# Maxima of three attention cores taken by a selecting product, with a new order of work on every engine

### What does this kernel compute?

```python
x = x + rmsnorm(attn(layernorm(x)) @ w_proj) * norm_w      # causal, rope, 4 key heads for 16 query heads
x = x + xattn(layernorm(x), ctx)                           # q and k with bias, rms norm and weight; 16 heads; output bias
h = layernorm(x)
x = x + sum_e combine[e] * (silu(h @ Wg[e].T) * (h @ Wu[e].T)) @ Wd[e].T \
      + (silu(h @ Sg.T) * (h @ Su.T)) @ Sd.T               # 8 experts of width 176, top 2 by softmax; shared width 352

def attention(q, k, v):
    scores = einsum('bqhd,bkhd->bhqk', q, k) / sqrt(16)    # self: causal mask
    return einsum('bhqk,bkhd->bqhd', softmax(scores), v)
```

### What does the change do?

For the attention cores self.0, self.1 and x.0, whose `self_nm`/`x_nm` steps leave the list of `sync`, `mT` gets the negative of the maxima's rows (72 rows, zeros beyond the 24 that count) and stays where it is: each head's score products have 96 rows instead of 99, and one or two more products with `one`, 128 columns of `sel_exp` that hold ones in the three rows of that head, subtract the maximum in the bank. The other five cores keep the DMA. Besides:

- The lists of all five engines are in a new order. In it batch 0's context keys (`ctx_k.0`) come before its first head transposes, the key and value weights are loaded second and third, and batch 0's context is loaded into `oT`.
- `warm` has 53 products in ten places, not 78 in six.
- DVE takes from POOL, in batch 0, the rope sums (`rot`), the rest and low parts of q, and `W0`'s low part; and `A12.3` and `A13.3`, the last two low parts of the activation.
- The shared chunk 12 moves from second place in `CHUNKS` to the last.
- The last addition and the store of each batch go in two halves.
- ACT runs one small copy at its start.

```diff
 PLAN = {
     "tensor": """
-        warm0.0 ln0_T.0 warm1.0 qkv0.0 qkv1.0 warm2.0 self_T0.0 self_Tk.0 self_T1.0 self_T2.0 self_T3.0 self_m0.0 self_m1.0 self_m2.0 self_m3.0
...
+        warm0.0 ln0_T.0 warm1.0 qkv0.0 qkv1.0 warm2.0 ctx_k.0 warm3.0 self_T0.0 self_T1.0 self_Tk.0 self_T2.0 self_T3.0 self_m0.0 self_m1.0 self_m2.0
+        self_m3.0 self_m4.0 ln0_T.1 self_m5.0 self_m6.0 ctx_v.0 self_m7.0 self_m8.0 self_m9.0 self_m10.0 self_m11.0 qkv0.1 self_m12.0 self_m13.0
+        self_nm0.0 qkv1.1 self_m14.0 self_m15.0 self_s0.0 self_s1.0 self_s2.0 self_s3.0 self_s4.0 self_s5.0 self_s6.0 self_nm1.0 self_v0.0 self_s7.0
+        self_s8.0 self_s9.0 self_s10.0 self_s11.0 self_v1.0 self_s12.0 self_s13.0 self_s14.0 self_s15.0 self_v2.0 warm4.0 self_v3.0 warm5.0 self_T0.1
...
     "vector": """
+        ln0s.0 ln0n.0 W0.0 ln0s.1 ln0_T.0 qkv0.0 rot0.0 qkv1.0 rot1.0 q_rest0.0 q_rest1.0 q_low0.0 q_low1.0 const.0 ctx_k.0 self_T0.0 self_Tk.0
+        self_T2.0 ln0n.1 self_m0.0 self_m1.0 self_m2.0 self_m3.0 self_m4.0 self_m5.0 self_m6.0 ln0_T.1 self_m7.0 self_m8.0 self_m9.0 self_m10.0
...
     "gpsimd": """
-        A12.3 M10.3 A13.3""",
...
+        A13.2 A0.3 A1.3 M0.3 A2.3 M1.3 M2.3 A3.3 A4.3 M3.3 A5.3 M4.3 A6.3 M5.3 A7.3 M6.3 A8.3 M7.3 A9.3 M8.3 A10.3 M9.3 A11.3 M10.3""",
     "sync": """
-        x_load.0 W0.0 ident.0 W1.0 x_load.1 x_load.2 x_load.3 W2.0 W3.0 W4.0 W5.0 self_nm0.0 W6.0 W7.0 self_nm1.0 self_D1.1 self_D3.1 W8.0 W9.0
...
+        x_load.0 W0.0 ident.0 x_load.1 x_load.2 W1.0 x_load.3 W2.0 W3.0 W4.0 W5.0 W6.0 W7.0 W8.0 W9.0 self_D1.1 self_D3.1 W10.0 W11.0 ctx_D0.0
+        ctx_D1.0 ctx_D2.0 ctx_D3.0 W12.0 W13.0 W14.0 W15.0 x_D1.0 x_D3.0 W16.0 W17.0 W18.0 W19.0 self_D1.2 self_D3.2 ctx_D0.1 self_nm0.2 ctx_D1.1
...
-WARM = (12, 8, 23, 12, 15, 8,)
-WARM_FIRST = 3
+WARM = (12, 8, 6, 5, 7, 2, 6, 3, 2, 2,)
+WARM_FIRST = 4
...
-CHUNKS = [NCH - 1] + list(range(NEC, NCH - 1)) + list(range(NEC))
+CHUNKS = [NCH - 1] + list(range(NEC, NCH - 2)) + list(range(NEC)) + [NCH - 2]
...
+
+        def context_of(b):
+
+            return ctxT if b else oT[:, 0:KC]
+
...
-        mT = sb("mT", [3 * NH // 2, 2, S], BF16)
+        mT = sb("mT", [WIDE, 2, S], BF16)
...
+        placed = {kind: [b for name, number, b in tokens("sync") if name == kind + "_nm" and number == 0] for kind in KINDS}
...
         pieces = [(by_row_chunk("w_attn"), wqkv[0][:], wqkv[1][:]),
+                  (by_row_chunk("k_img_w"), wkv[0][:, :, 0:D], wkv[1][:, :, 0:D]),
+                  (by_row_chunk("v_img_w"), wkv[0][:, :, D:], wkv[1][:, :, D:]),
                   (by_row_chunk("w_proj"), wp[0][:], wp[1][:]),
                   (by_row_chunk("q_w"), wq[0][:], wq[1][:]),
-                  (by_row_chunk("k_img_w"), wkv[0][:, :, 0:D], wkv[1][:, :, 0:D]),
-                  (by_row_chunk("v_img_w"), wkv[0][:, :, D:], wkv[1][:, :, D:]),
                   (by_row_chunk("o_w"), wo[0][:], wo[1][:])]
-        W_QKV, W_PROJ, W_Q, W_K, W_V, W_O = range(1, 7)
+        W_QKV, W_K, W_V, W_PROJ, W_Q, W_O = range(1, 7)
...
+        def weight_low(e, engine):
+            def step(b, n):
+                e.wait_ge(wh_ready, n + 1)
+                if n:
+                    e.wait_ge(wl_ready, n)
+                w = pieces[n][1].shape[2]
+                for cols in (slice(0, w // 2), slice(w // 2, w)):
+                    ins = engine.tensor_tensor(pieces[n][2][:, :, cols], staged(n)[:, :, cols], pieces[n][1][:, :, cols], ALU.subtract)
+                ins.then_inc(wl_ready, 1)
+            return step
+
+        def rotated(e, engine):
+            def step(b, t):
+                e.wait_ge(*rope_parts(b, t + 1))
+                engine.tensor_tensor(rot[:, t], rot[:, t], rot2[:, t], ALU.add).then_inc(rot_ready.sem, 1)
+            return step
+
+        def act_low(e, engine):
+            def step(b, m):
+                r = P if CHUNKS[m] < NCH - 1 else FLAST
+                e.wait_ge(*ah_ready(b, m + 1))
+                if m:
+                    e.wait_ge(*al_ready(b, m))
+                engine.tensor_tensor(act_p[1][0:r, m % 2], act[0:r, m % 2], act_p[0][0:r, m % 2], ALU.subtract).then_inc(al_ready.sem, 1)
             return step
...
-                "W": weight, "ctx": context_low, "qkv": rotated, "ln0s": ln(0), "ln1s": ln(1), "ln2s": ln(2), "bias": o_bias,
+                "W": weight_low(e, L), "ctx": context_low, "qkv": rotated(e, L), "ln0s": ln(0), "ln1s": ln(1), "ln2s": ln(2), "bias": o_bias,
...
             def maxima_out(kind):
                 def step(b, half):
                     e.wait_ge(*banks.ready(kind + "_nm", b, half))
-                    V.tensor_copy(mT[:, half], banks[kind + "_nm", b, half][0:3 * NH // 2, 0:S]).then_inc(mT_ready[kind].sem, 1)
+                    ps = banks[kind + "_nm", b, half]
+                    if b in placed[kind]:
+                        ins = V.tensor_copy(mT[0:3 * NH // 2, half], ps[0:3 * NH // 2, 0:S])
+                    else:
+                        ins = V.tensor_scalar(mT[:, half], ps[0:WIDE, 0:S], -1.0, None, ALU.mult)
...
             def ffn_add(b):
                 e.wait_ge(*down_done(b, NCH))
-                V.tensor_tensor(x[:, b], two(Y[:]), x[:, b], ALU.add).then_inc(x3_ready.sem, 1)
+                for t in range(TT):
+                    V.tensor_tensor(x[:, b, t], two(Y[:])[:, t], x[:, b, t], ALU.add).then_inc(x3_ready.sem, 1)
...
             def store(b):
-                sp.wait_ge(*x3_ready(b, 1))
-                sp.dma_start(out_v[b], x[:, b]).then_inc(out_done.sem, 16)
+                for t in range(TT):
+                    sp.wait_ge(*x3_ready(b, t + 1))
+                    sp.dma_start(out_v[b][:, t], x[:, b, t]).then_inc(out_done.sem, 16)
...
+                "qkv": qkv, "W": weight_low(e, V), "rot": rotated(e, V), "A": act_low(e, V), "ctx_k": ctx_keys, "ctx_v": ctx_values, "ck_norm": ctx_norm, "xq": xq, "xq_norm": xq_norm,
+                "xq_rest": rest("xq", e, V), "xq_low": low("xq", e, V), "q_rest": rest("q", e, V), "q_low": low("q", e, V),
...
-                    if h % (NH // 2) == 0:
-                        e.wait_ge(*m_placed[kind][h // (NH // 2)](b, 16))
+                    half = h // (NH // 2)
+                    if h % (NH // 2) == 0 and b in placed[kind]:
+                        e.wait_ge(*m_placed[kind][half](placed[kind].index(b), 16))
+                    elif h % (NH // 2) == 0:
+                        e.wait_ge(*mT_ready[kind](b, half + 1))
+                        e.wait_ge(sel_loaded, 32)
                     ps = banks[st, b, h]
                     banks.wait_free(e, st, b, h)
-                    if kind == "self":
+                    one = sel_exp[:].rearrange("k i c -> k (i c)")[:, h % (NH // 2) * F:][:, 0:P]
+                    if kind == "self" and b not in placed[kind]:
+                        kT, qT = KT_s[0:SW, h // GQ], QT[0:SW, h]
+                        e.matmul(diagonal(ps), mask_q[:], identb[:].unsqueeze(1).to_broadcast([P, 2, P]),
+                                 start=True, stop=False, skip_group_check=True)
+                        e.matmul(ps[:, 0:S], kT[:, 0:P], qT, start=False, stop=False, skip_group_check=True)
+                        e.matmul(ps[:, S:S + P], kT[:, P:S], qT[:, P:S], start=False, stop=False, skip_group_check=True)
+                        e.matmul(ps[:, 0:S], one, mT[:, half], start=False, stop=False, skip_group_check=True)
+                        ins = e.matmul(ps[:, S:S + P], one, mT[:, half, P:S], start=False, stop=True, skip_group_check=True)
+                    elif kind == "x" and b not in placed[kind]:
+                        kT, qT = KT_x[0:SW, h], QT[0:SW, h]
+                        e.matmul(ps[:, 0:S], kT[:, 0:P], qT, start=True, stop=False, skip_group_check=True)
+                        e.matmul(ps[:, S:2 * S], kT[:, P:S], qT, start=False, stop=False, skip_group_check=True)
+                        ins = e.matmul(two(ps[:]), one, mT[:, half].unsqueeze(1).to_broadcast([WIDE, 2, S]), start=False, stop=True, skip_group_check=True)
+                    elif kind == "self":
                         kT, qT = KT_s[0:SK, h // GQ], QT[0:SK, h]
                         e.matmul(diagonal(ps), mask_q[:], identb[:].unsqueeze(1).to_broadcast([P, 2, P]),
                                  start=True, stop=False, skip_group_check=True)
```

More of the change, by code:

```diff
@@ L48 @@
[L48 to L71, removed]
@@ new lines @@
+        self_o0.0 self_o1.0 self_Tk.1 self_T1.1 self_m0.1 self_m1.1 self_y.0 self_m2.1 self_m3.1 self_m4.1 self_m5.1 self_m6.1 ln0_T.2 self_proj.0
+        self_m7.1 self_m8.1 self_m9.1 self_m10.1 ctx_k.1 self_m11.1 qkv0.2 qkv1.2 self_m12.1 self_m13.1 self_nm0.1 self_m14.1 self_m15.1 warm6.0
+        self_s0.1 self_s1.1 ln1_T.0 self_nm1.1 self_s2.1 self_s3.1 self_s4.1 self_s5.1 xq.0 self_v0.1 self_s6.1 self_s7.1 self_s8.1 self_s9.1
+        self_s10.1 self_s11.1 self_s12.1 self_s13.1 self_v1.1 warm7.0 self_s14.1 self_s15.1 self_Tk.2 x_T0.0 self_v2.1 x_T1.0 x_m0.0 x_m1.0 x_m2.0
@@ new lines @@
```

(45 more changed lines are left out.)

162 lines of the change are left out of this document (64 added, 98 removed).

### What did one profiled run look like?

The page is one execution under the profiler, slowest core; times in us unless marked ns, Lnnn a source line. Parts: engine busy times, 40 slices in busy tenths (PEclk is TensorE's granted clock), DMA queues, the critical chain, the costliest instruction groups (busy, mean ns, idle before and its releaser), DMA issues.

```text
span 336.6 us, 8098 instructions
## 1 busy us (share of the span) xinstructions
PE 317.5 (94%) x2945; PEld 264.0 (78%) x2946; DVE 241.8 (72%) x645; ACT 193.2 (57%) x434; POOL 187.2 (56%) x328
## 2 busy tenths in 40 slices
PE   6999789897999999899999999999999999999993
...
DVE  5489499569949979995977899845996737455431
...
POOL 5776789939657534304635684443245326554663
PEclk9999999999899999999999999999999999999999
DMA  7423268245331404005410201112200000000000
...
DMA packets 40587, 19.99 MB, mean 59 GB/s; under 512 B 33004, under 2 KB 38860, under 8 KB 40548
## 3 DMA queue, kind: packets, MB, share of 16 engines
...
## 4 chain that ended last, share of the span: by engine, by line
PE 66%; DVE 16%; POOL 8%; issue 5%; ACT 3%; DMA 2%; POOLq 0%; DVEq 0%; ACTq 0%
PE bank L1063 27%; PE bank L1281 10%; PE bank L1205 7%; DVE mx L904 5%; PE bank L1145 3%; DVE mx L906 3%; PE bank L1086 2%; PE bank L1120 2%; PE bank L1182 2%; PE bank L1183 2%; DVE xn L829 2%; PE bank L1176 2%; PE bank L1268 2%; PE bank L1292 1%; PE bank L1178 1%
## 5 line engine op out<-in xcount | busy, mean ns | idle before, releaser
L654 ACT ACTIVATE prob<-bank 128x384 f32<-128x384 f32 (+1 forms) x128 | 62.0, 552 | 20.1 <-PE bank L1183 9.8
L759 POOL TENSOR_TENSOR act_l<-stage,act_h 128x256 fp32r<-128x256 f32 (+1 forms) x56 | 41.1, 738 | 36.1 <-ACT act_h L690 36.1
L765 POOL TENSOR_TENSOR stage<-stage 128x256 f32<-128x256 f32 x44 | 32.5, 739 | 25.4 <-DVE stage L1032 19.6
L1027 DVE SCALAR_TENSOR_TENSOR stage<-stage,bank 128x256 f32<-128x256 f32 (+1 forms) x56 | 23.2, 416 | 30.0 <-ACT stage L676 29.5
L906 DVE TENSOR_REDUCE mx<-bank 128x2 f32<-128x512 f32 x64 | 40.7, 679 | 1.2 <-PE bank L1145 1.2
L690 ACT CAST act_h<-stage 128x256 fp32r<-128x256 f32 (+1 forms) x56 | 22.6, 407 | 28.0 <-POOL stage L765 13.3
L676 ACT ACTIVATE stage<-bank 128x256 f32<-128x256 f32 (+1 forms) x56 | 21.5, 387 | 28.8 <-PE bank L1063 14.5
L1281 PE MATMUL bank<-wd_h,act_h 128*128 128x256 f32 (+1 forms) x112 | 33.9, 303 | 1.8 <-POOL act_l L759 1.8
L904 DVE TENSOR_REDUCE mx<-bank 128x3 f32<-128x384 f32 x64 | 31.9, 550 | 4.6 <-PE bank L1135 4.5
L1063 PE MATMUL bank<-fT_h,wg_h 128*128 128x256 f32 (+1 forms) x112 | 33.9, 303 | 0.2 <-DVE mx L906 0.2
L1281 PE MATMUL bank<-wd_l,act_h 128*128 128x256 f32 (+1 forms) x112 | 31.6, 282 | 0.0
...
## 6 DMA issues: line engine op xcount, KB each, us to landing
...
```

The costliest lines, as they stand in the source:

```text
L654: A.activation(prob[:, prob_turn[kind + "_s", b, h], 0:width], banks[kind + "_s", b, h][:, 0:width], ACT.Exp, scale=HD ** -0.5)\
L759: L.tensor_tensor(act_p[1][0:r, m % 2], act[0:r, m % 2], act_p[0][0:r, m % 2], ALU.subtract).then_inc(al_ready.sem, 1)
L765: L.tensor_tensor(act[:, n % 2], act[:, n % 2], cb[:, c // 2 % 2, c % 2 * S:(c % 2 + 1) * S], ALU.mult).then_inc(fc_ready.sem, 1)
L1027: V.scalar_tensor_tensor(part, part, 1.0, g, ALU.add, ALU.mult).then_inc(fa_ready.sem, 1)
```

### How fast was the old version?

| | us |
|---|---|
| median of 3 runs | 339.96 (338.48 to 342.88) |
| the profiled execution | 339.31 |
| its span in the trace | 336.6 |
| busy: PE, DVE, ACT, POOL | 317.5, 241.8, 193.2, 187.2 |

### Faster or slower?

Slower: a run takes 0.64% more time than it did.

The changed kernel takes 340.85 us (median of 20 runs, 339.63 to 345.17) against 338.81 us (337.91 to 343.07) for the kernel before, a ratio of 1.0064 with a 95% interval of 1.0051 to 1.0077: 0.6%, about 2 us, slower. The forecast was 335.3 us. The span of the profiled execution went from 336.6 to 338.8 us.

What follows compares the result with a forecast made beforehand. TensorE was taken to bound the kernel, busy 317.5 of 336.6 us. Its stream's +3.5 us, less 4 (hop), 1.8 (start) and 2.3 (tail), gave -4.6 us: 335.3 us predicted, between 329.5 and 341.

Steps and rivals of the forecast that it cites:

- selecting products: Self.0, self.1 and x.0: added TensorE products, 0.17 us per self-core head and 0.22 per cross-core head, 8.9 us in all.
- idle products removed: TensorE's filler products, mainly in the head: 25 fewer at 0.216 us each, 5.4 us off its stream.
- the hop of the maxima's rows: Transfer of 2.46 us ahead of each early core's first scores; of three, 4 us counted as gained.
- a quicker start: Kernel start: q's rope sum on VectorE, beside POOL's keys, shortens it by 1.5 to 2 us; 1.8 in the sum.
- the tail: Kernel end: expert chain starts one chunk sooner, last low parts leave POOL, 2 us; halved last addition and store, 0.3.
- My strongest way to the other side: Head bound by VectorE's maxima and loads; selecting products cost in full, early context keys stall first transposes; about 344 us.

### Why was the prediction wrong?

It forecast -4.6 us, and the change cost 2.0 (ratio 1.0064, interval 1.0051 to 1.0077). Its sum was: +8.9 us of selecting products, -5.4 of idle products removed, -4 for the hop of the maxima's rows, -1.8 for a quicker start, -2.3 for the tail. The first two terms came out: TensorE's busy time grew by 3.3 us, near the 3.5 of the sum. The other three ask that its idle time fall by 8.1 us; it fell by 1.1, from 19.1 to 18.0. Term by term:

**Idle products counted as time saved: the step that failed most.** I took 25 idle products off the time at 0.216 us each, and 8.1 us of waits besides. But they stood where TensorE would have waited, so removing them makes waits. Measured directly: on top of the selecting product in the old order, taking away 20 of them (4.3 us by that count) moved the ratio from 1.0118 to 1.0175, not down by 0.013. From 40 to 110 us, where they had stood, TensorE was idle 8.7 instead of 4.2 us, among other things for VectorE's maxima (1.30 us) and POOL's parts (1.29 us). Its granted clock around the cross core was down to 0.52 in a stretch of 5 us; with the idle products it had been 0.69 in such a stretch, but there it fell mostly on them. In the changed kernel the start has a dozen fewer of them, and the first maxima's rows were copied at 27.4 us, against 27.2 before. What the 25 are worth in the new order was not measured by itself.

This is a level of clock as well as a wait. Where TensorE stood 2.81 us for a low part, in the run with the tail's chunk order alone, the stretch of 308 to 314 us had a granted clock of 0.60, a mix of the two levels of 2.4 and 1.2 GHz. The Trainium skill, "TensorE: Matmul & The Clock Gate", section "HAM oscillation — how this bites in real kernels", tells of waits for a DMA between bursts of products, after each of which the next burst begins at the low clock. The trace agrees in that the burst behind the wait began at half speed, though here the wait was for POOL.

**The selecting products against the hop: the size near, by luck, and the reading wrong.** In the old order, with nothing else changed, they took 4.0 us more (2.3 to 5.7). So about 4.9 of the 8.9 us came back, near the 4 that I counted for the hop. But TensorE did not wait 4 us for it. In the whole kernel before it waited for these transfers 2.4 us ahead of the self cores' scores and 0.3 ahead of a cross core's:

```profile
PE bank L1176 <- DMA QT<-mT: 2.4, 2, 1.3
...
PE bank L1182 <- DMA QT<-mT: 0.3, 1, 0.3
```

In self.0 TensorE ran projections through the hop, and in self.1 the 12 idle products outlasted the rows, so the first scores came only 0.4 and 1.4 us sooner. What came back beyond the hop is that the self cores' products fill other waits of that part of the kernel: its idle time in the first 80 us fell from 9.2 to 4.9 us. With the product in the two self cores alone the kernel took 1.3 us more for 5.4 us of products, which leaves about 2.8 for the cross core's 3.5 us.

**The quicker start: did not come.** q's rope sum and parts on VectorE, beside POOL's keys, ended at 16.6 instead of 17.45 us. Then VectorE had the context keys ahead of the transposed heads, and the maxima began at 20.2 instead of 20.9 and were in rows 0.2 us later than before. VectorE is busy 10.86 of the 10.9 us from 17 us on, so work moved to it from a waiting engine only moves the queue; this is read from the trace and not tested by itself. My strongest way to the other side, a head bound by VectorE's maxima and by loads, was right in this, and TensorE waited 1.0 us for the low part of the context keys' weights; but it had the selecting products cost their full 8.9 us, and alone they cost 4.0.

```profile
17.00:27.90 10.90, 10.87 (x116) 9.85 (x114) 10.86 (x25) 5.61 (x12) 7.04 (x14) 1.00 0.17 50
```

The first scores of self.0 did begin at 27.9 instead of 30.9 us, but by the hop and the projections that no longer stood ahead of them: with the new order and the DMA they began at 30.8, after a wait of 2.6 us.

**The tail: the mechanism right, its price left out.** From the end of the last gate/up product to the end of the last down product it was 333.22 - 320.42 = 12.8 us before and is 335.74 - 324.02 = 11.7 us in the changed kernel, and the halved addition and store gave 0.3 more, from 3.4 to 3.1 us: 1.4 of the 2.3 us forecast. The wait itself got 1.8 us shorter, but two down products stand behind it now, not one. And an expert chunk now comes one earlier, so TensorE waits ahead of it for a low part and for the router's ranking, 1.3 us in all where before it did not wait:

```profile
305.54 0.36 PE L1328 MATMUL bank<-wd_h,act_h 128*128 128x256 f32 x1 [0.76 <-POOL act_l L552]
306.98 0.30 PE L1305 MATMUL bank<-identb,cp 128*72 128x128 bf16 x2 [0.50 <-DVE cp L1041]
```

In the old order a harder form of the same chunk order, in the last batch alone, with a down product right behind the ranking, cost 3.5 us (ratio 1.0102, 1.0052 to 1.0151).

**The main cause of the measured outcome.** The selecting products lengthen TensorE's stream, and what they free is worth less than they cost: 4.0 us slower alone. The new order with its fewer idle products takes back about 2 of these 4 by the middle values (1.0118 and 1.0064, whose intervals overlap), where I had counted 9.5 for it. It cannot be had without the product: with the DMA put back in all cores it took 351.66 us (ratio 1.0374), since little covers the hop there. Put back in the cross core alone it took about 2 us more than the changed kernel. In the changed kernel x.0's scores come 4.5 us sooner: by then TensorE has been idle 2.0 us less and has done 2.5 us less of its stream. Behind them it has 5.8 us more to do, 3.5 of them the cross core's own products and the rest work that the new lists put there, and is idle 0.9 us more. That is 6.7 us against 4.5, the 2.2 us by which the span grew.

**Still open.** From 120 us to 320 us TensorE is idle 3.4 us longer than before. Some 2.1 of these lie between 120 and 280 us, spread over waits for VectorE's maxima, fT's low part, POOL's parts and others, none longer than 0.6 us at once; the granted clock was 0.88 from 140 to 150 us there. Which move of the lists makes them was not tried. It was not tried either how the changed kernel does with its old chunk order, or with more idle products.
